# Group norm and depthwise convolutions: low parts, the rest and the norm chain in another order, and another order at the start

## The diff under test

The order of work changes in four places; the arithmetic does not, apart from small instructions of the weights' work that are joined. (1) On VectorE the low part comes ahead of `aggregate` in the channel where both stand. (2) On GpSimd the rest's low part comes directly behind its high part. (3) Aggregation, variance, root, reciprocal and scale come one channel earlier in all groups but the first (`late`), and 16 instead of 14 of a group's 21 statistics are taken in the group before. (4) At the start the first chunk of x is loaded ahead of the bias vectors, three weight loads change queue, VectorE takes the statistics of chunk 0 ahead of the weights' work, and GpSimd zeroes the slots and fills the rest strip in another order.

```diff
-    LATE = 3
+    LATE = 2
...
-    N_SMALL = 5
-    N_EARLY = 2 * PER
+    N_SMALL = 8
+    N_EARLY = 16
...
-    SPREAD_AT = 5
-    VAR_AT = 5
-    ROOT_AT = 5
-    RECIP_AT = 6
-    SCALE_AT = 6
+    SPREAD_AT = 4
+    VAR_AT = 4
+    ROOT_AT = 4
+    RECIP_AT = 5
+    SCALE_AT = 5
...
@@ sync @@
-            for dst, src, n in small[N_SMALL:]:
-                load_small(sp, dst, src, n)
             for e in range(AHEAD):
+                if e == 1:
+                    for dst, src, n in small[N_SMALL:]:
+                        load_small(sp, dst, src, n)
...
@@ gpsimd, start @@
-            for j in range(1, XRING):
+            def zero_slot(j):
                 nc.gpsimd.memset(xin[:, j, :, 0:HALO], 0.0).then_inc(slots_zeroed, 1)
                 nc.gpsimd.memset(xin[:, j, :, HALO + PIX:SLOT], 0.0).then_inc(slots_zeroed, 1)
...
+            pool.wait_ge(const_ready, 1)
+            for j in range(1, XRING - 1):
+                zero_slot(j)
+
+            pool.wait_ge(rstrip_zeroed, 1)
+            pool.wait_ge(strip_ready, 1)
...
+            filled.then_inc(rstrip_ready, 1)
+            pool.wait_ge(rstrip_ready, 1)
+            zero_slot(XRING - 1)
...
@@ gpsimd, steps @@
+                late = 1 if g == 0 else 0
...
                         if i2 % CHUNK == 0:
                             rest_high(g2, i2 // CHUNK)
+                            rest_low(g2, i2 // CHUNK)
...
-                    if there and i2 % CHUNK == 0:
-                        rest_low(g2, i2 // CHUNK)
-                    if i == SCALE_AT and not last_group(g):
+                    if i - late == SCALE_AT and not last_group(g):
...
@@ vector, start @@
+            for s in range(PER):
+                statistics(0, s)
             dve.wait_ge(weights_loaded, 160)
...
-            link(nc.vector.tensor_tensor(kmax[:, :], kmax[:, :], bia[:, 1, :], ALU.max))
-            link(nc.vector.tensor_scalar(kmax[:, :], kmax[:, :], 1e-30, None, ALU.max))
+            link(nc.vector.scalar_tensor_tensor(out=kmax[:, :], in0=kmax[:, :], scalar=1e-30, in1=bia[:, 1, :], op0=ALU.max, op1=ALU.max))
...
-            for s in range(NSTAT):
+            for s in range(PER, NSTAT):
                 last = statistics(0, s)
...
@@ vector, steps @@
-                    a, b = NSTAT - PER, LATE + 1
+                    a, b = NSTAT - PER, LATE + late + 1
...
-                    if more[1] and i == LATE:
+                    if more[1] and i - late == LATE:
                         last.then_inc(stat_step, 1)
-                        aggregate(g + 1)
                     g2, i2, there = later(g, i, 2)
                     if there:
                         low(g2, i2)
+                    if more[1] and i - late == LATE:
+                        aggregate(g + 1)
```

More of the change, by code:

```diff
@@ L441, in _ @@
                                   ones_at[CONST_AT:P, 1:2].unsqueeze(2).to_broadcast([P - CONST_AT, 3, P])).then_inc(const_ready, 1)
+            pool.wait_ge(const_ready, 1)
[3 more added lines that the diff above has]
+            pool.wait_ge(strip_ready, 1)
+            for part, kind in enumerate((0, 1, 0)):
+                for w in range(REST):
+                    taps = strip[:, IR - TAPS:, :, kind, OW - TAPS + PAD - w:]
+                    filled = nc.gpsimd.tensor_copy(rstrip[:, part, w, IR - TAPS:, :, 1:1 + TAPS - PAD + w], taps)
+            filled.then_inc(rstrip_ready, 1)
+            pool.wait_ge(rstrip_ready, 1)
+            zero_slot(XRING - 1)
             def pads(g, k, side):
@@ L493, in scale_and_shift @@
                 nc.gpsimd.tensor_scalar(nrm[:, 1:2], nrm[:, 0:1], mv[:, 0:1], -1.0, ALU.mult, ALU.mult).then_inc(norm_ready, 1)
-            pool.wait_ge(const_ready, 1)
             pool.wait_ge(outside_ready, 1)
@@ L616, in steps @@
                     if not last_group(g):
-                        if i == ROOT_AT:
+                        if i - late == ROOT_AT:
                             standard_deviation(g + 1)
@@ L712, in _ @@
                                                 op0=ALU.mult, op1=ALU.max))
-            link(nc.vector.tensor_tensor(kmax[:, :], kmax[:, :], bia[:, 1, :], ALU.max))
-            link(nc.vector.tensor_scalar(kmax[:, :], kmax[:, :], 1e-30, None, ALU.max))
+            link(nc.vector.scalar_tensor_tensor(out=kmax[:, :], in0=kmax[:, :], scalar=1e-30, in1=bia[:, 1, :], op0=ALU.max, op1=ALU.max))
             link(nc.vector.reciprocal(krec[:, :], kmax[:, :]))
-            link(nc.vector.tensor_scalar(krec[:, :], krec[:, :], KSCALE, None, ALU.mult))
-            link(nc.vector.tensor_tensor(kabs[:, :, :], flat, krec[:, :].unsqueeze(2).to_broadcast([NB, CHUNK, 49]), ALU.mult))
+            link(nc.vector.scalar_tensor_tensor(out=kabs[:, :, :], in0=flat, scalar=KSCALE,
+                                                in1=krec[:, :].unsqueeze(2).to_broadcast([NB, CHUNK, 49]), op0=ALU.mult, op1=ALU.mult))
             dve.wait_ge(strip_zeroed, 1)
@@ L724, in _ @@
             nc.vector.tensor_scalar(chcol[:, :], kmax[:, :], 1.0 / (KSCALE * XSCALE), None, ALU.mult).then_inc(chcol_ready, 1)
-            link(nc.vector.tensor_tensor(bia[:, 0, :], bia[:, 0, :], krec[:, :], ALU.mult))
+            link(nc.vector.scalar_tensor_tensor(out=bia[:, 0, :], in0=bia[:, 0, :], scalar=KSCALE, in1=krec[:, :], op0=ALU.mult, op1=ALU.mult))
             link(nc.vector.tensor_copy(bhi[:, :], bia[:, 0, :]))
@@ L747, in steps @@
                 first = g == 0
+                late = 1 if first else 0
                 more = [g + d < GROUPS for d in range(3)]
@@ L756, in steps @@
                 for i in range(CG):
-                    if more[1] and i == SPREAD_AT:
+                    if more[1] and i - late == SPREAD_AT:
                         dve.wait_ge(half_done[0], g * CG + i + 1)
@@ L761, in steps @@
                     first_half(g, i)
-                    if more[1] and i == VAR_AT:
+                    if more[1] and i - late == VAR_AT:
                         variance(g + 1)
-                    if more[1] and i == RECIP_AT:
+                    if more[1] and i - late == RECIP_AT:
                         reciprocal(g + 1)
@@ L863, in steps @@
                         pe.wait_ge(band_loaded[i // CHUNK], (g + 1) * N_BAND * 16)
-                    convolve(g, i, i == SPREAD_AT and not last_group(g))
+                    convolve(g, i, i - late == SPREAD_AT and not last_group(g))
                     if there and not ahead:
```

## The computation

```python
# x: (32, 384, 56, 56) f32; 32 groups of 12 channels
def _gn(v, G=32, eps=1e-5):
    g = v.reshape(B_, G, C_ // G, H_, W_)
    m = jnp.mean(g, axis=(2, 3, 4), keepdims=True)
    s = jnp.var(g, axis=(2, 3, 4), keepdims=True)
    return ((g - m) / jnp.sqrt(s + eps)).reshape(v.shape)
...
bias = (b77 + b53 + b35)[None, :, None, None]
conv(x) = dwconv(x, w77, 3, 3) + dwconv(x, w53, 2, 1) + dwconv(x, w35, 1, 2) \
    + dwconv(dwconv(x, w7w, 0, 3), w7h, 3, 0) + dwconv(dwconv(x, w5w, 0, 2), w5h, 2, 0) + bias
x = x + conv(_gn(x))
```

## Baseline

| | before |
|---|---|
| median of 3, us | 1260.17 (1260.11 to 1260.97) |
| profiled execution: own time / span, us | 1260.03 / 1258.2 |
| TensorE matmul busy | 1183.2 us (94%) |
| VectorE busy | 1138.9 us (91%) |
| ScalarE busy | 1044.6 us (83%) |
| GpSimd busy | 1040.8 us (83%) |
| DMA, mean over the span | 315 GB/s |
| granted TensorE clock | 0.999 of full speed |

### One profiled run, no edit

How to read it: one execution, slowest core, us unless ns; L and a number is a source line. 1 busy time by engine, 2 the same in 40 slices (tenths; PEclk the granted TensorE clock), 3 DMA queues, 4 the chain that set the end, 5 groups by cost and what they waited for, 6 DMA issues and landing times.

```text
span 1258.2 us, 37862 instructions
## 1 busy us (share of the span) xinstructions
PE 1183.2 (94%) x14676; PEld 1168.1 (93%) x14676; DVE 1138.9 (91%) x1726; ACT 1044.6 (83%) x1195; POOL 1040.8 (83%) x1463
## 2 busy tenths in 40 slices
PE   1799999999999999999999999999999999999998
PEld 1699999999999999999999999999999999999997
DVE  8799999999999999999999999999999999999965
ACT  2688888888888888888888888888888888888886
POOL 5688888988888988888988888888888888888885
PEclk9999999999999999999999999999999999999999
DMA  8998989898989898989888989888989888898543
GB/s 316 341 347 318 330 320 333 323 321 323 328 321 343 316 328 317 333 318 338 320 326 317 332 321 337 315 322 329 326 327 332 320 324 328 324 330 327 191 180 155
DMA packets 139493, 396.18 MB, mean 315 GB/s; under 512 B 19402, under 2 KB 31147, under 8 KB 139316
## 3 DMA queue, kind: packets, MB, share of 16 engines
q1 hardware_dynamic: 138660, 393.43, 85.8%
q10 hardware_dynamic: 656, 0.34, 0.1%
HBM read 238.13 MB, written 155.58 MB: 313 GB/s over the span
## 4 chain that ended last, share of the span: by engine, by line
PE 68%; DVE 11%; POOL 8%; issue 5%; ACT 4%; DMA 2%; SPq 1%; ACTq 0%; POOLq 0%
PE cps L823 28%; PE tps L795 23%; PE cps L834 14%; DVE xL L681 3%; POOL xin L526 3%; DVE bns L653 3%; ACT xT L559 3%; POOL xin L447 2%; PE tps L792 2%; DVE triple L658 2%; ACT y L565 2%; POOL z L455 2%; DVE xin L688 1%; DVE spread L661 1%; POOL zr L476 1%
## 5 line engine op out<-in xcount | busy, mean ns | idle before, releaser
L823 PE MATMUL cps<-band,xT 122*128 122x168 f16 (+1 forms) x6912 | 618.9, 234 | 1.2 <-DMA rband<-rest_strip 1.2
L526 POOL TENSOR_TENSOR xin<-xin,y 128x490 f32<-128x490 f32 x383 | 437.5, 1142 | 165.7 <-ACT y L565 152.0
L681 DVE TENSOR_TENSOR xL<-tps,xT 120x1152 f16<-120x1152 f32 x384 | 515.0, 1341 | 3.3 <-ACT xT L559 3.3
L823 PEld LDWEIGHTS cps<-band,xT 122*128 122x128 f16 x6912 | 505.6, 97 | 1.9 <-DMA rband<-rest_strip 1.4
L559 ACT ACTIVATE xT<-tps 120x1280 f16<-120x1280 f32 x384 | 470.9, 1226 | 19.6 <-PE tps L792 16.8
L795 PE MATMUL tps<-ident,z 128*120 128x128 f32 x3456 | 441.6, 273 | 18.6 <-DVE xL L681 16.3
L795 PEld LDWEIGHTS tps<-ident,z 128*120 128x120 f32 x3456 | 374.3, 137 | 25.0 <-issue 19.9
L653 DVE BATCH_NORM_STATS2 bns<-xin 128x6 f32<-128x448 f32 x672 | 386.5, 613 | 7.5 <-DMA xin<-in_x_dram 7.5
L552 ACT ACTIVATE z<-xin,norm 128x720 f32<-128x720 f32 x384 | 377.6, 984 | 13.1 <-POOL xin L447 13.0
L565 ACT ACTIVATE y<-cps,chan 128x490 f32<-128x490 f32 x383 | 256.6, 670 | 149.1 <-PE cps L834 149.1
L834 PE MATMUL cps<-band,xL 122*128 122x168 f16 (+1 forms) x3456 | 372.9, 234 | 1.4 <-DVE xL L681 1.4
(11 more groups left out here) (75 smaller groups left out, 182.9 us busy)
## 6 DMA issues: line engine op xcount, KB each, us to landing
out_dram<-xin SPq DMA_DIRECT2D x380, 392.0 KB, 3.8
xin<-in_x_dram SPq DMA_DIRECT2D x192, 560.0 KB, 6.2
xin<-in_x_dram SPq DMA_DIRECT2D x192, 476.0 KB, 6.9
band<-taps_strip SPq DMA_DIRECT2D x96, 252.0 KB
rband<-rest_strip SPq DMA_DIRECT2D x96, 78.8 KB
band<-taps_strip SPq DMA_DIRECT2D x186, 4.5 KB
band<-bias_strip SPq DMA_DIRECT2D x96, 5.2 KB
out_dram<-xin SPq DMA_DIRECT2D x4, 196.0 KB, 2.3
```

The lines of the kernel that those rows point to most:

```text
L526: nc.gpsimd.tensor_tensor(xs, xs, y[:, i % 2, :].rearrange("p (r w) -> p r w", w=WIDTHS[1]), ALU.add).then_inc(sum_done, 1)
L681: nc.vector.tensor_tensor(xL[0:KP, i % 3, :], tps[0:KP, i % 2, 0:NT * P], xT[0:KP, i % 3, 0:NT * P], ALU.subtract).then_inc(lo_ready, 1)
L823: nc.tensor.matmul(dst[:, :, col:col + cols], xT[0:KB, i % 3, t * P:(t + 1) * P], mats[part][:, :, 0:cols], start=(t, part) == (spans[h][0 ...
```

## Measured

Change in run time: -3.6%.

The changed kernel takes 1215.10 us (median of 4, 1214.5 to 1217.26), the kernel before 1260.3 us (4 runs) beside it. The ratio is 0.9644, with a 95% interval of 0.9627 to 0.9660: 45.2 us less.

The account below looks back on a forecast made before the run. TensorE was taken to bound the kernel where the change acts. Removing both stalls gives 31 x 1.44 = 44.6 us at most, less about 4 us for remaining waits, so 41 us, with the start even: 1219 us, range 1213 to 1235.

Parts of the forecast that it names:

- 1.44 us of each group is stall: TensorE, steady groups: a group of twelve channels takes 37.84 us, some 1.44 us of it stall from two waits.
- slow restart: TensorE, behind each of the two waits: accounts for what the waits leave of the 1.44 us a group.
- About 4 us off for waits that stay or take their place: TensorE's waits: about 4 us taken off the gain of at most 44.6 us, leaving 41 us.
- The low part ahead of the aggregation removes VectorE's stall: VectorE, channel 3 of each group: aggregation of about 1.3 us goes behind the low part; 16.3 us in 33 waits should go.
- the norm chain's move and the rest's new place remove GpSimd's: GpSimd: 1.6 us chain one channel earlier, rest's low part ahead of a 1.1 us add; 20.4 us in 31 waits go.
- The rest's low part comes some 2.4 us earlier: GpSimd: the rest's low part comes some 2.4 us earlier, against a wait of at most 0.9 us.
- About 1.1 us lies between a low part's end and its use: VectorE to TensorE: about 1.1 us of slack lets the following channel carry the aggregation's delay.
- The start comes out even, within 2 us: Start: earlier chunk 0 and statistics against later weights' work and strips; about even, 2 us allowed either way.
- The way to the other side: First bands delayed, transfers at 325 GB/s cannot follow a shorter group; about 1264 us, chance of slower 0.04.

## Looking back

### Why the prediction was right

The main cause of the 45.2 us is that two waits of TensorE, which came back in each of 31 group changes, are gone; a group takes 36.39 us instead of 37.84 us, and 31 x 1.45 us makes 45.0 us. TensorE is now busy for 1077.7 us of a steady stretch of 1078 us.

*TensorE bounds the kernel, and 1.44 us of each group is stall.* Right, within a hundredth: 1.45 us came back. Counting the period of a group, and not the listed waits alone (20.4 and 16.3 us), was what gave the right size. With the rest's low part moved alone, the wait of 0.66 us a group went and 0.85 us came back. What the prediction calls a slow restart is in the rows mostly lost overlap: without a wait the rest's transpose starts 0.16 us before the transposes ahead of it end, behind a wait it cannot, and only 0.05 us is a longer transpose.

*About 4 us off for waits that stay or take their place.* This is the term that was mis-sized, and the whole miss: nothing took their place. 1260.2 - 44.6 would have been 1215.6 us; 1219 us was forecast and 1215.1 us measured.

*The low part ahead of the aggregation removes VectorE's stall; the norm chain's move and the rest's new place remove GpSimd's.* Both go, and each remedy works, but the list was incomplete: the chain's move removes VectorE's stall as well. With the norm chain alone moved ahead the kernel took 1217.5 us, 43.0 us less, both waits gone; with the two orders alone, and the chain left in its place, it took 1215.1 us. Either half of the change does nearly all of the work, and their gains must not be added. (The 2.4 us between the two halves is not clear of the noise; a group takes 36.39 and 36.38 us in them.) The prediction saw the chain's move as a matter of GpSimd only. The channel into which the aggregation moved holds one statistic (0.53 us) instead of two, and there the small multiply behind the aggregation takes 0.17 us instead of 0.63 us, since it no longer runs into GpSimd's add. With the chain moved and that one statistic put back the kernel took 1234.0 us, and the multiply 0.67 us; how much of that wait is the statistic's and how much the multiply's was not measured apart.

*The rest's low part comes some 2.4 us earlier.* Nearly: 2.2 us. Before it ended 0.74 us behind the time at which TensorE would have taken it, and after the change 1.46 us ahead of it (620.34 and 621.80 us). With the chain's move alone it ended 0.47 us ahead, and with its new place alone 0.21 us ahead (632.50 and 632.71 us), so either was enough.

*About 1.1 us lies between a low part's end and its use.* Right: with the chain moved and two statistics in its channel, a low part that started 1.47 us later than in a channel without aggregation held TensorE up for 0.44 us, so 1.03 us was free.

*The start comes out even, within 2 us.* Right: with the old start put back under the new steady order the kernel took 1215.4 us against 1215.1 us. The first convolution came 0.37 us earlier than before, which is not clear of the spread: with the old start it came between 36.42 and 37.84 us in seven kernels, with the new one at 36.39 us.

*The way to the other side: the first bands come later, and transfers cannot follow a shorter group.* The first convolution did not come later, and the transfers followed, from 325 to 337 GB/s in the steady stretch; the one wait of TensorE for a transfer that is left is 0.4 us, at the first convolution.

### What to carry to other kernels

Read the cost of a wait that returns from the period of the loop with and without it, not from the wait's own length. Before adding up the parts of a change, ask for each stall how many of the parts remove it: here two disjoint halves gave 45.7 and 43.0 us, and both together 45.2 us. And when a step is moved from one turn of a loop to the next, look at what else stands in the turn that it lands in.

### What the runs showed of the hardware

A VectorE instruction of 0.17 us can take 0.6 us because of what GpSimd does at that moment. The `spread` multiply, which stands between the aggregation and the small matmul and has both inputs in SBUF, had a median of 0.634 us over its 32 executions before and of 0.170 us with the low part alone put ahead of it. It is long where it starts inside GpSimd's add, and ends with that add: before, it ran from 625.56 to 626.19 us beside an add from 625.03 to 626.16 us. Where it starts just ahead of the add (601.76 us, add at 601.78 us, with the chain alone moved) it takes 0.17 us. The Trainium skill, page SBUF — State Buffer, section "Who interferes with whom", says that a VectorE instruction with two SBUF inputs contends with a GpSimd instruction that reads SBUF, not with one that only writes it, and that the order of issue decides who blocks. The rows of `spread` agree, with 0.63 us behind the start of the add and 0.17 us ahead of it.

Another pairing shows at the start before, with GpSimd memsets, which only write (timeline, both engines, 96x4 elements on VectorE):

```profile
6.96 1.77 POOL L422 MEMSET xin<- 128x2016 f32 x1
7.58 0.16 DVE L714 TENSOR_TENSOR kmax<-kmax,bia 96x4 f32<-96x4 f32 x1
7.78 2.70 DVE L715 TENSOR_SCALAR kmax<-kmax 96x4 f32<-96x4 f32 x1
8.68 1.77 POOL L421 MEMSET xin<- 128x2016 f32 x1
10.40 1.79 POOL L422 MEMSET xin<- 128x2016 f32 x1
...
10.72 1.50 DVE L717 TENSOR_SCALAR krec<-krec 96x4 f32<-96x4 f32 x1
...
13.22 0.16 DVE L724 TENSOR_SCALAR chcol<-kmax 96x4 f32<-96x4 f32 x1
```

The first of them lasts to the end of a memset that started after it. The change joins both into their neighbours, which takes some 4 us off the weights' work, and yet the start came out even, since the statistics run ahead of that work now.

TensorE's matmul busy time fell by 11.6 us with the same 14,676 matmuls and the same granted clock, while its weight loads went from 1168.1 to 1168.6 us. Lost overlap is about as much: in each group before, the rest's transpose lost 0.16 us of overlap and took 0.05 us longer, and the nine transposes behind the wait for the low part lost 0.16 us and took 0.02 us longer, together 31 x 0.39 = 12.1 us (an estimate from the rows of one group). The Trainium skill, page Perfetto Trace Analysis, section "Identifying the Most-Contended Engine", holds the weight loads' busy share to be a better measure of TensorE than that of matmuls, because pipelined matmuls look shorter in a trace. That agrees here: by weight loads the share rose from 93% to 96% through the shorter span alone.
